# Four chained transformer layers: cross scores two rounds deep, the fourth layer's batches interleaved, a new start

## The chip, the cores and the metric

The kernel runs on one core of a Trainium2 chip. The time is device microseconds of one launch, as the median of several runs; the profile is of one further execution. PE is TensorE (matrix products and transposes), PEld its weight load, DVE VectorE, ACT ScalarE, POOL GpSimd, SP SyncE, which here issues most DMAs.

## What is computed

The input x is 4 batches of 512 tokens with 256 channels, in fp32. Four layers follow one another; each takes x and a condition vector and 64 context rows per batch. Cut to what matters:

```python
# layers 0, 1, 2   (16 heads of 16 channels, 64 context rows)
mod = silu(cond) @ w_ada + b_ada                    # 9, 6 and 6 vectors of 256
h = ln(x) * (1 + scale) + shift
x = x + gate * (self_attention(h) @ w_so + b_so)    # layer 0: windows of 128, shifted by 64
q = ln(x) [modulated in layer 0] @ w_q + b_q
x = x + [gate *] (cross_attention(q, context) @ w_co + b_co)   # layer 0: the 16 largest of 64 scores
h = ln(x) * (1 + scale) + shift
x = x + gate * (mlp(h))                             # SwiGLU, tanh-GELU, exact GELU
# layer 3
nx = ln(x) * gamma + beta
ev = softmax(nx @ Wq @ (context @ Wk).T / 16) @ (context @ Wv)
c = concat([nx, ev, cond])                          # 768 wide
pr = softmax(c @ router_W + router_b)               # 3 experts
routed = sum_e pr[e] * (silu(c @ e_w1[e] + e_b1[e]) @ e_w2[e] + e_b2[e])
g = sigmoid(silu(c @ gate_w1 + gate_b1) @ gate_w2 + gate_b2)
x = x + g * (routed @ out_w + out_b)
```

## The kernel before

x stays in on-chip memory (`x_all`) for the whole run. Layers 0 to 2 are twelve phases, `i = 4 * layer + batch`. A phase has a preparation (`prepare`: layer norm, transpose, `qk` products in four pieces, each split into a high and a low part and put to DRAM scratch, then `v`), a setup (keys and values of the cross attention, gate rows), a self attention (`core`: stacks loaded back from DRAM, score tiles and their row maxima, `keys`, exponentials, `weigh`, `heads`), and, for each half h of 256 tokens, a lane of dependent steps: `out_s`, residual, norm, `query`, four rounds of cross scores, `heads_x`, `out_x`, residual, norm, `up`, GELU, `down`, residual. The preparation of phase i+1 runs beside phase i.

The order of instructions on each engine is not written by hand there: a list scheduler (`Plan.orders`, L96 to L183) places stages one by one, by their estimated durations in `make_plan` (L191 on), by the length of the work that hangs on them, by a handicap per stage (`behind`) and by lanes whose order is fixed. Each engine then runs its list in that order and waits at semaphores, so a late operand holds up all that stands behind it on that engine.

One round of cross scores goes: `scores` on PE (L1131) → in layer 0, ACT copies them (`sc_ev`) and DVE takes out the 16 largest in eight-at-a-time steps (`top_max`, `top_more`, L1700 to L1706), in layers 1 and 2 DVE takes the row maximum (`smax`, L1690) → ACT exponentiates (`ex`) → PE transposes (`pT`, L1140) → ACT copies to `hid` (`px`, L1438) → the next round's `scores`. Scores and transposed probabilities of a half share one PSUM bank, so one round is in flight for each half.

The fourth layer is written out by hand, with one loop over the four batches: keys (L1244) and their product with Wq (L1250), on even batches the folding of the values of two batches through the experts' weights (L1229), transposes of the normed x (L964), scores (L1266), then 14 hidden blocks of 128 (L1277: two products over `hT`; L1279: one product of the transposed probabilities with the folded values, on the 64 partitions of that batch), router (L1296 to L1298), three experts (L1312), gate product (L970), transposes of the routed sum (L1334), out product (L970) and the residual on DVE (L1824 to L1826). Nothing of batch b+1 is issued before batch b is through on PE.

The beginning is written out too: PE forms the modulations of layers 0, 1 and 2 in a row (L948: 72, 48 and 48 products, each with 4 columns), DVE adds biases into `mod`, and SP writes all the gates to DRAM with 14 DMAs whose elements are single fp32 values scattered in `mod` (L729), ahead of the first `put` of the queries and keys (L740 to L743) on its queue. ACT issues layer 1's 17 weight loads right after the modulations.

## Time and profile before

| what | us |
|---|---|
| median of 3 runs | 2256.65 (2254.84 to 2262.45) |
| the profiled execution | 2235.25 |
| its span | 2233.5 |
| PE busy | 1881.2 (84%) |
| DVE busy | 1265.1 (57%) |
| ACT busy | 775.1 (35%) |
| POOL busy | 249.3 (11%) |
| first self-attention tile | 126.90 |
| first gate rows of the phases 1, 2, 3, 4, 5 fetched | 192.7, 343.6, 494.0, 644.6, 825.6 |
| last gate rows of phase 11 fetched | 1719.9 |
| last `down` of phase 11 ends | 1821.6 |

The profiled execution is 21.4 us below the median. Busy shares are averages over stages: the beginning, layer 0, layers 1 and 2, the last phase's tail and the fourth layer each have another limit. A phase's first gate rows (L774) are fetched when the phase before has added its self attention, its last ones when that phase is through, so these times mark the stages. Names in the rows are the program's buffers; `bank` is PSUM, and "hid", "probs", "work" serve several purposes. A fp32 product of 128x512 appears as two records.

### The profile page before, as it was taken

The page shows a single profiled execution, that of the slowest core. Times are in us where ns is not written, and L with a number is a line of the kernel's source. Part 1 is how long each engine was busy: PE and PEld are TensorE (multiplying, and loading weights), DVE is VectorE, ACT ScalarE, POOL GpSimd, SP SyncE. Part 2 cuts the span into 40 slices and gives each one's busy share as a digit, 9 for nine tenths or more (in the row PEclk, how much of TensorE's full clock was granted, in tenths as well). Part 3 has the DMA queues.
Part 4 walks back from the last instruction along what each step waited for, and adds up shares of the span by engine and source line. Part 5 has one row for each costly group of instructions (what it writes and reads, how often), then busy time and mean ns, then how long its engine had stood idle before and what let it go on. Part 6 is the DMA issues. An engine that isn't in the chain of part 4 may idle for free. (4 is left out here: it accounts for less than half of the span.)

```text
span 2233.5 us, 25582 instructions
## 1 busy us (share of the span) xinstructions
PE 1881.2 (84%) x9297; PEld 1137.7 (51%) x9297; DVE 1265.1 (57%) x3366; ACT 775.1 (35%) x1211; POOL 249.3 (11%) x395
## 2 busy tenths in 40 slices
PE   5367687778778789899999999999998869899988
PEld 5135465555534454454646454464645555555545
DVE  1047866976787847858585766768473521213122
ACT  0023333233234325545464544445454222212121
POOL 1012001111011002110111111020110010000000
PEclk9877798989989898999999999999999888999979
DMA  7654222204002104212130312414100010000000
GB/s 248 53 149 92 74 47 74 49 7 106 16 3 64 44 29 133 61 53 66 29 88 17 99 23 81 113 35 104 20 4 4 34 66 1 10 1 10 0 10 10
DMA packets 76277, 118.68 MB, mean 53 GB/s; under 512 B 15867, under 2 KB 35448, under 8 KB 75640
## 3 DMA queue, kind: packets, MB, share of 16 engines
q1 hardware_dynamic: 59073, 94.23, 17.2%
q10 hardware_dynamic: 17078, 22.82, 3.9%
q8 instruction: 74, 1.21, 0.2%
q14 instruction: 52, 0.42, 0.1%
HBM read 74.00 MB, written 39.87 MB: 51 GB/s over the span
## 5 line engine op out<-in xcount | busy, mean ns | idle before, releaser
L1413 ACT ACTIVATE probs<-bank 128x1024 f32<-128x1024 f32 x288 | 294.6, 1023 | 357.5 <-PE bank L1085 316.2
L1640 DVE TENSOR_REDUCE nm<-bank 128x2 f32<-128x1024 f32 x256 | 311.4, 1216 | 179.8 <-PE bank L1059 178.8
L1170 PE MATMUL bank<-hR_all,weights 128*128 128x256 f32 x1024 | 254.8, 398 | 36.5 <-DVE hid L1736 29.1
L1170 PEld LDWEIGHTS bank<-hR_all,weights 128*128 128x128 f32 x1024 | 193.6, 196 | 85.0 <-DVE hid L1736 39.9
L970 PE MATMUL bank<-weights,hid 128*128 128x256 f32 x832 | 190.8, 384 | 6.6 <-DVE xn L1807 4.4
L970 PEld LDWEIGHTS bank<-weights,hid 128*128 128x128 f32 x832 | 154.5, 190 | 36.5 <-issue 7.6
L1447 ACT ACTIVATE hid<-bank,vecs 128x256 f32<-128x256 f32 x192 | 84.0, 472 | 232.6 <-PE bank L1170 232.5
L1103 PE MATMUL bank<-probs,v_aug 128*32 128x512 f32 x1024 | 146.0, 644 | 21.5 <-ACT probs L1413 20.9
L1085 PE MATMUL bank<-q_stack,k_stack 64*128 64x512 f32 x512 | 130.4, 506 | 21.7 <-ACT probs L1413 16.6
L1807 DVE SCALAR_TENSOR_TENSOR xn<-bank,pr,xn 128x256 f32<-128x256 f32 x48 | 23.2, 484 | 195.9 <-PE bank L1312 195.1
L1059 PE MATMUL bank<-k_stack,q_stack 56*128 56x512 f32 x512 | 122.0, 472 | 14.4 <-DVE nm L1640 13.1
L996 PE MATMUL bank<-hT,weights 128*128 128x512 f32 x192 | 104.3, 670 | 30.9 <-DVE split L1605 29.7
L1085 PEld LDWEIGHTS bank<-q_stack,k_stack 64*128 64x128 f32 x512 | 50.2, 193 | 154.4 <-issue 113.0
L1674 DVE TENSOR_TENSOR bank<-bank,gate_rows 128x512 f32<-128x512 f32 x56 | 39.1, 698 | 142.9 <-PE bank L970 93.5
L1277 PE MATMUL bank<-hT,weights 128*128 128x512 f32 x224 | 118.9, 663 | 0.0
L1131 PE MATMUL bank<-k_bd,qT_all 128*128 128x512 f32 x192 | 113.8, 677 | 5.5 <-ACT hid L1438 5.4
L846 POOL TENSOR_SCALAR var_eps_r<-mv_r 128x2 f32<-128x2 f32 x48 | 11.9, 248 | 739.6 <-DVE mv_r L1582 738.7
L1059 PEld LDWEIGHTS bank<-k_stack,q_stack 56*128 56x128 f32 x512 | 49.9, 191 | 81.7 <-issue 50.0
L1438 ACT COPY hid<-bank 128x512 f32<-128x512 f32 x96 | 55.2, 584 | 100.8 <-PE bank L1140 100.8
L1730 DVE RECIPROCAL p_tm_all<-bank 128x256 f32<-128x256 f32 x48 | 84.0, 1750 | 3.9 <-PE bank L1151 3.5
L1140 PE MATMUL bank<-ident,p_tm_all 128*128 128x128 f32 x384 | 66.1, 302 | 21.7 <-DVE p_tm_all L1724 21.5
L1605 DVE SCALAR_TENSOR_TENSOR split<-bank,vecs,split 128x512 fp32r<-128x512 f32 x48 | 35.8, 746 | 84.9 <-ACT split L1392 84.5
(236 smaller groups left out, 2943.5 us busy)
## 6 DMA issues: line engine op xcount, KB each, us to landing
q_stack<-q_scratch SPq DMA_DIRECT2D x96, 192.0 KB, 4.6
k_stack<-k_scratch SPq DMA_DIRECT2D x96, 192.0 KB, 5.0
q_scratch<-split SPq DMA_DIRECT2D x24, 512.0 KB, 2.7
k_scratch<-split SPq DMA_DIRECT2D x24, 512.0 KB, 2.9
q_scratch<-split SPq DMA_DIRECT2D x24, 256.0 KB, 3.0
k_scratch<-split SPq DMA_DIRECT2D x24, 256.0 KB, 3.2
gate_rows<-gate_scratch SPq DMA_DIRECT2D x28, 128.0 KB, 2.9
q_stack<-m_rows SPq DMA_DIRECT2D x96, 32.0 KB
```

The lines of the kernel that those rows point to most:

```text
L970: i = mm(bank[:, bk, t * C:(t + 1) * C], lhs(k, 2 * h + t), rhs(k), start=(k == 0), stop=(k == kn - 1))
L996: ins = mm(bank[:, X, :], W[L]["qkv"][:, k, m * P:(m + 1) * P], hT[:, k, :], start=(k == 0), stop=(k == KC - 1))
L1059: ins = mm(bank[:, S + e, :], q_stack[rows[e], g, r, t * P:(t + 1) * P], k_stack[rows[e], g, r, :], start=True, stop=True)
L1085: ins = mm(bank[:, K + e, :], k_stack[rows[e], g, pair, c * P:(c + 1) * P], q_stack[rows[e], g, pair, :], start=True, stop=True)
L1103: ins = mm(bank[32 * j:32 * j + 32, O, :], v_aug[:, c, 4 * g + j, :], probs[:, j, :], start=(c == 0), stop=(c == KCH[L] - 1))
L1131: ins = mm(bank[:, R + h, :], qT[h][:, k, t * P:(t + 1) * P], k_bd[:, k, :, :], start=True, stop=(L != 2))
L1170: ins = mm(bank[:, R + h, e * HT:(e + 1) * HT], W[L]["m1"][:, k, m * P:(m + 1) * P], hR[h][:, k, :], start=(k == 0), stop=(k == KC - 1))
L1277: i = mm(bank[:, B + m % 4, :], lhs, hT[:, k, :], start=(k == 0), stop=False)
L1413: act(probs[:, 2 * pair:2 * pair + 2, :], bank[:, K:K + 2, :], ACT.Exp, scale=SCALE).then_inc(p_ok.sem, 1)
L1447: ins = act(hid[:, h, n, :], bank[:, R + h, e * HT:(e + 1) * HT], [ACT.Silu, ACT.Gelu_apprx_tanh, ACT.Gelu][L], bias=vecs[:, m:m + 1])
L1640: ins = V.tensor_reduce(nm[:, t, 4 * g + 2 * r:4 * g + 2 * r + 2], bank[:, S:S + 2, :], AX.X, ALU.max, negate=True)
L1730: link(V.reciprocal(sums, bank[:, R + h, HT:2 * HT]))
```

## The change

1. **Beginning.** The loads of the small vectors and of layer 0's modulation weights are split over the queues of SP and ACT; batch 0's x has a semaphore of its own. The modulations become planned stages: `ada(L)`, `mod(L)`, then `gate_T(L)`, in which PE transposes the gate columns of `mod` into rows of 4 partitions, `gate_ev(L)` (an ACT copy) and `gate_put(L)`, one DMA of 4 rows by 768 or 512 per layer in place of the 14. Layers 1 and 2 have their modulations after the first transposes and `qk` pieces of phase 0. Layer 1's weight loads on ACT's queue come after `ada(2)`.
2. **Cross scores.** `scores(n+1)` no longer waits for `px(n)` but for `px(n-1)` and the reading of its bank by `sc_ev(n)` or `smax(n)`; each half has two buffers for copied scores (`score_sb`) and, in layers 1 and 2, for probabilities (`p_turn`). In exchange `pT(n)` waits until `scores(n+1)` has been read out of the bank, too. The planner has new durations, SLACK 0.2 in place of 0.05, other handicaps for the top-k, and a table HOLD of 62 handicaps by engine, stage and layer.
3. **Fourth layer.** Keys of all four batches are formed at once; these, the first folded values and batch 0's norm, scores, softmax and router become stages of the planner's lane "Z", so that they can stand among the last phase's steps. In the loop, batch b+1's transposes, scores, softmax, transposed probabilities and router stand between the experts of batch b, and batch b's gate product, transposes of the routed sum and out product between the first hidden blocks of batch b+1. The folded product takes all 128 partitions; the other batch's 64 rows of the probabilities are zero. The last batch's sigmoid comes before its last expert. The output goes out in 4 DMAs per batch, the first after half 0.

PE has 5901 matmul instructions in place of 5911, DVE 2865 in place of 2874; ACT loads 48 function tables in place of 44 and issues 87 DMAs in place of 76, SP issues 464 in place of 482, POOL makes 60 copies in place of 76.

The core of the diff:

```diff
+HOLD = {
+    ("A", "ev_a", 0): 40, ("A", "ev_a", 1): -60, ("A", "ev_r", 1): -60, ("A", "ex", 1): -70, ("A", "exp", 2): -100,
...
+    ("V", "res", 0): 30, ("V", "top_max", 0): 55, ("V", "v", 0): -40, ("V", "v", 1): 30, ("V", "vx", 0): 50,
+}
+SLACK = 0.2
+BEHIND = [10.0, 60.0]
-SLACK = 0.05
-BEHIND = [20.0, 0.0]
...
-        for n in range(4):
-            p.add(ln, "PE", "scores", (i, h, n), 0.9 if L < 2 else 1.4, [("A", "px", i, h, n - 1) if n else ("A", "q", i, h), ("G", "kbd", i)] + ([("A", "px", i, 0, 3)] if STAGGER and L == 0 and h and n == 0 else []))
+        def scores(n):
+            free = [("A", "q", i, h), ("G", "kbd", i)] if n == 0 else [("A", "sc_ev", i, h, 0) if L == 0 else ("V", "smax", i, h, 0)] if n == 1 else [("A", "px", i, h, n - 2)]
...
+        def transposed(n):
+            p.add(ln, "PE", "pT", (i, h, n), 0.5, [("V", "top_mask", i, h, n) if L == 0 else ("A", "ex", i, h, n),
+                                                                            ("A", "px", i, h, 2) if n == 3 else ("A", "sc_ev", i, h, n + 1) if L == 0 else ("V", "smax", i, h, n + 1)])
             p.add(ln, "A", "px", (i, h, n), 0.48, [("PE", "pT", i, h, n)])
+        scores(0)
+        for n in range(4):
+            if n < 3:
+                scores(n + 1)
+            probabilities(n)
+            transposed(n)
...
+    for L in range(3):
+        p.add("Y", "PE", "ada", (L,), 15.0 if L == 0 else 10.0, [("S", "ada_load"), ("A", "gate_ev", 1)] if L == 2 else [("A", "gate_ev", 0)] if L else [])
+        p.add("Y", "V", "mod", (L,), 1.2 if L == 0 else 0.9, [("PE", "ada", L)])
+        p.add("Y", "PE", "gate_T", (L,), 0.4, [("V", "mod", L)])
+        p.add("Y", "A", "gate_ev", (L,), 0.8, [("PE", "gate_T", L)])
+        p.add("Y", "S", "gate_put", (L,), 0.8, [("A", "gate_ev", L)], lag=2.5)
...
-            for L in range(3):
-                for j in GATES[L]:
-                    gc = ADA_AT[L] + GATE_OF[L][j]
-                    for k in range(KC):
-                        sp.dma_start(gate_scratch[L, j].rearrange("b (k p) -> k p b", k=KC)[k], mod[:, gc + k, :],
-                                     allow_slow_non_contiguous=True).then_inc(d_gput, 16)
+            def gate_put(L):
+                sp.wait_ge(gT_ok, L + 1)
+                at_least(sp, d_gput, 16 * L)
+                n = len(GATES[L])
+                sp.dma_start(gate_scratch[L, :, 0:n, :], gate_tm[L][:, 0:n * C].rearrange("b (j c) -> b j c", c=C)).then_inc(d_gput, 16)
...
-                            i = mm(bank[:, B + m % 4, :], folded[own, m * P:(m + 1) * P], pT3[own, :], start=False, stop=True)
+                mm(bank[:, B + m % 4, :], vW[b // 2][:, m * P:(m + 1) * P], pT_of[b % 2], start=False, stop=True).then_inc(up_ps3.sem, 1)
```

SP's queue at the beginning, the order before: L722 are the last modulation weights, L729 the gate puts, L774 the gate rows of phase 0, L740 to L743 the first queries and keys.

```order
L722 DMA v_aug<-in_L_xcond_ada_w 128x1536
L729 DMA gate_scratch<-mod 128x4x1 x14
L774 DMA gate_rows<-gate_scratch 128x256 x3
L740 DMA q_scratch<-split 128x1024
L741 DMA q_scratch<-split 128x512
L743 DMA k_scratch<-split 128x2x512
```

And after (L818 is a gate put, L812 loads layer 2's modulation weights, L862 the gate rows, L828 to L831 queries and keys):

```order
L806 DMA hid<-in_L_xcond_W_mod 128x1536 x2
L818 DMA gate_scratch<-rest_all 4x768
L812 DMA weights<-in_L_xcond_ada_w 128x1536 x2
L862 DMA gate_rows<-gate_scratch 128x256 x3
L828 DMA q_scratch<-split 128x1024
L829 DMA q_scratch<-split 128x512
L818 DMA gate_scratch<-xn 4x512
L831 DMA k_scratch<-split 128x2x512
```

One put stands ahead of the first queries in place of 14, and layer 1's put stands between queries and keys.

PE in layer 0, a stretch of cross rounds, before: L1131 are scores, L1140 `pT`, L1170 `up`, L1100 `weigh`, L970 an output product.

```order
L970 MATMUL bank<-weights,hR_all 128x256 x4
L1140 MATMUL bank<-ident,p_tm_all 128x128 x4
L1131 MATMUL bank<-k_bd,qT_all 128x512
L1100 MATMUL bank<-probs,v_aug 32x128 x16
L964 MATMUL bank<-ident,xn 128x128 x4
L1170 MATMUL bank<-hR_all,weights 128x256 x8
L1140 MATMUL bank<-ident,p_tm_all 128x128 x4
L1170 MATMUL bank<-hR_all,weights 128x256 x4
L1131 MATMUL bank<-k_bd,qT_all 128x512
```

And after: L1238 are scores, L1253 `pT`, L1225 `up`, L1185 `keys`, L1169 transposes of maxima.

```order
L1225 MATMUL bank<-hR_all,weights 128x256 x4
L1185 MATMUL bank<-q_stack,k_stack 128x128 x8
L1169 MATMUL bank<-ident,nm_two 8x128 x4
L1238 MATMUL bank<-k_bd,qT_all 128x512
L1185 MATMUL bank<-q_stack,k_stack 128x128 x8
L1238 MATMUL bank<-k_bd,qT_all 128x512
L1253 MATMUL bank<-ident,p_tm_all 128x128 x4
```

Before, scores follow the transposes of the round ahead; after, two rounds of scores stand ahead of the transposes of the first.

PE in the fourth layer, between two batches, before: L1312 is the last expert, L970 the gate and the out product, L1334 transposes of the routed sum, L1244 and L1250 the keys, L964 transposes, L1266 scores, L1277 the next batch's first hidden blocks, L1289 its transposed probabilities.

```order
L1312 MATMUL bank<-weights,probs 128x256 x16
L970 MATMUL bank<-weights,hid 128x256 x8
L1334 MATMUL bank<-ident,xn 128x128 x8
L970 MATMUL bank<-weights,hT 128x256 x8
L1244 MATMUL bank<-ctx_two,weights 128x64 x4
L1250 MATMUL bank<-kxT,qT_all 128x64 x4
L964 MATMUL bank<-ident,xn 128x128 x8
L1266 MATMUL bank<-rest_all,hT 128x64 x8
L1277 MATMUL bank<-hT,weights 128x512 x4
L1289 MATMUL bank<-ident,p_one 128x128 x4
```

And after, around the last expert: L1442 are experts, L1390 the next batch's transposed probabilities, L1400 to L1402 the first of four groups of its router.

```order
L1442 MATMUL bank<-weights,hid 128x256 x16
L1390 MATMUL bank<-ident,p_one 128x128 x4
L1442 MATMUL bank<-weights,probs 128x256 x16
L1400 MATMUL bank<-weights,rest_all 128x3 x2
L1401 MATMUL bank<-v_aug,p_tm_all 128x3
L1402 MATMUL bank<-router_diag,ones_pair 128x3
```

After the last of these groups it goes on with the gate product (L1047), the next batch's hidden blocks (L1428, L1429) and this batch's transposes (L1460):

```order
L1047 MATMUL bank<-weights,hid 128x256 x8
L1428 MATMUL bank<-rest_all,weights 128x512 x2
L1429 MATMUL bank<-p_tm_all,v_aug 128x512
L1428 MATMUL bank<-rest_all,weights 128x512 x2
L1429 MATMUL bank<-p_tm_all,v_aug 128x512
L1460 MATMUL bank<-ident,xn 128x128 x8
```

The transposes, scores and softmax of the next batch have left the boundary; its router stands right behind the last expert, and hidden blocks stand between the gate product and the transposes.

## Rows read from the trace of the kernel before

**Rows 1.** Stage table (windows): start:end, length, busy us by engine, PEclk, DMA share, GB/s.

```profile
0.00:126.90 126.90, 55.72 (x201) 43.66 (x202) 17.55 (x47) 8.73 (x16) 13.40 (x44) 0.88 0.68 157
...
343.60:494.00 150.40, 117.11 (x692) 82.96 (x692) 112.36 (x511) 47.86 (x78) 19.87 (x28) 0.89 0.20 47
...
825.60:1720.00 894.40, 835.54 (x4378) 455.57 (x4376) 606.04 (x895) 430.31 (x640) 133.18 (x191) 0.97 0.24 60
1720.00:1821.60 101.60, 81.08 (x396) 57.54 (x397) 36.35 (x60) 26.59 (x49) 10.53 (x17) 0.87 0.06 20
1821.60:2233.50 411.90, 367.02 (x1237) 218.50 (x1235) 91.97 (x240) 85.98 (x156) 10.66 (x28) 0.90 0.04 14
```

**Rows 2.** Timeline of the beginning: start us, us, engine, line, operation, [idle before <-releaser].

```profile
22.16 15.49 PE L948 MATMUL bank<-cond_s,weights 128*128 128x4 f32 x72 [6.72 <-DMA weights<-in_L_xcond_w_ada]
...
62.61 35.17 SPq L729 DMA_DIRECT2D gate_scratch<-mod  x14
...
80.17 1.02 ACT L1378 ACTIVATE hT<-bank,mod 128x256 f32<-128x256 f32 x2 [15.95 <-issue]
...
83.62 3.75 PE L996 MATMUL bank<-hT,weights 128*128 128x512 f32 x4 [1.20 <-ACT hT L1378]
...
110.39 0.38 SPq L740 DMA_DIRECT2D q_scratch<-split  x1
...
117.13 0.37 SPq L743 DMA_DIRECT2D k_scratch<-split  x1
...
126.90 0.66 PE L1055 MATMUL bank<-k_stack,q_stack 56*128 56x128 f32 x8 [0.66 <-DMA k_stack<-k_scratch]
```

**Rows 3.** The page's costliest groups: busy us, mean ns | idle before, releaser.

```profile
L1605 DVE SCALAR_TENSOR_TENSOR split<-bank,vecs,split 128x512 fp32r<-128x512 f32 x48 | 35.8, 746 | 84.9 <-ACT split L1392 84.5
```

**Rows 4.** The DMA view of the gate puts, line 729.

```profile
DMA to landing us min/median/max: 9.5/15.1/27.7
```

**Rows 5.** The page's list of DMA issues: count, KB each, median us to landing.

```profile
q_stack<-q_scratch SPq DMA_DIRECT2D x96, 192.0 KB, 4.6
...
q_scratch<-split SPq DMA_DIRECT2D x24, 512.0 KB, 2.7
```

**Rows 6.** The chain that ended last, fourth layer, batch 0: start us, us, what.

```profile
1825.92 9.99 DMA weights<-in_L_xcond_e_w
...
1859.34 3.44 PE bank L1277 x8
...
1906.49 7.10 PE bank L1312 x32
...
1913.60 1.72 PE bank L1277 x4
1915.31 1.05 PE bank L1279 x2
1916.37 1.91 PE bank L1277 x4
```

**Rows 7.** Timeline of TensorE between batches 2 and 3, and at the end.

```profile
2118.85 3.72 PE L970 MATMUL bank<-weights,hid 128*128 128x256 f32 x16 [1.10 <-DVE xn L1807]
...
2134.59 2.16 PE L964 MATMUL bank<-ident,xn 128*128 128x128 f32 x8 [4.41 <-DVE xn L1586]
...
2223.32 3.72 PE L970 MATMUL bank<-weights,hT 128*128 128x256 f32 x16 [0.73 <-ACT hT L1508]
```

**Rows 8.** Windows of TensorE, fourth layer: length, busy us (instructions), PEclk, DMA share, GB/s.

```profile
1867.20:1877.40 10.20, 10.20 (x13) 0.50 0.00 0
...
2134.70:2145.00 10.30, 9.10 (x30) 0.57 0.00 0
...
2155.00:2172.00 17.00, 17.00 (x20) 0.53 0.00 1
```

**Rows 9.** DVE's waits in layer 0's second batch: us in total, times, longest.

```profile
DVE hid L1736 <- ACT hid L1447: 14.3, 10, 3.4
```

**Rows 10.** Timeline of the tail of phase 11, TensorE: a round of cross scores.

```profile
1767.80 1.12 PE L1131 MATMUL bank<-k_bd,qT_all 128*128 128x512 f32 x2 [0.68 <-ACT hid L1438]
```

More of the change, by code:

```diff
@@ L115, in add @@
         self.ops[key] = (us, list(after), lag, table, block)
-        self.behind[key] = behind
+        layer = layer_of(args[0]) if args else 3
+        self.behind[key] = behind + HOLD.get((engine, stage, layer), 0.0)
         self.lanes.setdefault((engine, lane), []).append(key)
@@ new lines, in probabilities @@
+        def probabilities(n):
+            if L == 0:
+                p.add(ln, "V", "top_max", (i, h, n), 1.82, [("A", "sc_ev", i, h, n), ("PE", "pT", i, h, n - 1)], behind=top)
+                for m in (1, 2, 3):
+                    p.add(ln, "V", "top_more", (i, h, n, m), 1.5, [], behind=top)
+            p.add(ln, "A", "ex", (i, h, n), 0.52, [("V", "top_max" if L == 0 else "smax", i, h, n)], table="exp")
+            if L == 0:
+                p.add(ln, "V", "top_mask", (i, h, n), 0.6, [("A", "ex", i, h, n)])
@@ new lines, in make_plan @@
+    p.add("Z", "A", "kx_all", (), 0.6, [("PE", "kx_all"), ("V", "v", last, 1)])
+    p.add("Z", "PE", "vT", (), 1.9, [("A", "exp", last, steps - 1, 1)])
+    p.add("Z", "A", "vT", (), 0.6, [("PE", "vT"), ("V", "heads", last, NQ - 1)])
+    for h in range(2):
+        p.add("Z", "V", "mom3", (0, h), 1.1, done)
+        p.add("Z", "G", "rstd3", (0, h), 1.1, [("V", "mom3", 0, h)])
+    for h in range(2):
+        p.add("Z", "V", "norm3", (0, h), 0.7, [("G", "rstd3", 0, h)])
+        p.add("Z", "PE", "tr3", (0, h), 0.6, [("V", "norm3", 0, h), ("V", "heads", last, NQ - 1) if h else ("V", "vx", last)])
+        p.add("Z", "A", "ev3", (0, h), 1.0, [("PE", "tr3", 0, h)])
@@ new lines, in make_plan @@
+    p.add("Z", "PE", "kq_all", (), 1.9, [("V", "wq"), ("A", "kx_all")])
+    p.add("Z", "A", "kq_all", (), 0.6, [("PE", "kq_all")])
+    p.add("Z", "PE", "fold", (0,), 2.0, [("A", "vT"), ("PE", "weigh", last, steps - 1)])
+    p.add("Z", "A", "fold", (0,), 0.6, [("PE", "fold", 0)])
+    p.add("Z", "PE", "sx3", (0,), 2.1, [("A", "kq_all"), ("A", "ev3", 0, 1)])
+    p.add("Z", "V", "max3", (0,), 1.0, [("PE", "sx3", 0), ("V", "heads", last, NQ - 1)])
+    p.add("Z", "A", "exp3", (0,), 2.1, [("V", "max3", 0)], table="exp")
@@ new lines, in _ @@
+            folded_values(0, 1, O)
+            folded_values(0, 2, X)
+            for b in range(NB):
+                for m in range(4, 2 * RC):
+                    hidden(b, m)
+                if b == 0:
+                    pe.wait_ge(vW_ok, 4)
+                    folded_values(1, 1, A)
+                    folded_values(1, 2, A + 1)
+                if b + 1 < NB:
+                    for h in range(2):
+                        tr3(b + 1, h)
+                expert(b, 0)
+                for m in range(2 * RC, 3 * RC):
+                    hidden(b, m)
+                if b + 1 < NB:
+                    sx3(b + 1)
+                hidden(b, NX * RC)
+                hidden(b, NX * RC + 1)
+                expert(b, 1)
+                if b + 1 < NB:
+                    pT_3(b + 1)
+                    expert(b, 2)
+                    router3(b + 1)
+                    gate3(b)
+                    hidden(b + 1, 0)
+                    hidden(b + 1, 1)
+                    to_out(b)
+                    hidden(b + 1, 2)
+                    hidden(b + 1, 3)
+                else:
+                    gate3(b)
+                    expert(b, 2)
+                    to_out(b)
+                out3(b)
@@ L1792, in _, with start_sum @@
+            def start_sum(b):
+                if b == 0:
+                    for h in range(2):
+                        wait(rT_in[h], NPH - 1, 2)
+                else:
+                    wait3(rT_ps3, b - 1, 2)
                 for e in range(NX):
```

933 lines of the change are left out of this document (538 added, 395 removed), and 11 rows, old and new, of the table HOLD.

## The prediction, made before any run of the changed kernel

> **What bounds the kernel now.** The stage table comes first [rows 1], because each stage has another limit. The beginning takes 126.9 us with PE busy for 55.7 of them: mostly waiting. A batch of layer 0 takes 150.4 us, PE busy 117.1 and DVE 112.4: neither is full, they wait for each other. From 825.6 to 1720 PE is busy 835.5 of 894.4 us at clock 0.97, so layers 1 and 2 are PE-bound. The last phase's tail has 101.6 us, 20.5 of them without PE. The fourth layer has 411.9 us, PE busy 367.0, granted clock 0.90: PE-bound, with gaps and slow stretches.
>
> The timeline of the beginning tells why [rows 2]: the first modulation ends at 22.2 + 15.5 = 37.7, but ACT modulates batch 0 only at 80.2, after 16.0 us of "issue", its own 17 weight loads. The first queries are ready near 83.6 + 3.75 and two splitting operations of 0.75 each (DVE's, [rows 3]; I take ACT's as equal), so at 89, and go to DRAM at 110.4, as the 14 gate puts hold SP's queue for 35.2 us from 62.6 on. A gate put takes 9.5 to 27.7 us to land [rows 4], a put of 512 KB 2.7 [rows 5]. In the fourth layer the chain is nearly all PE [rows 6], with waits at each boundary [rows 7] and stretches at half clock [rows 8].
>
> **The change part by part.** The sum is made against the profiled 2235.25; the median is 21.4 us (0.96%) above it.
>
> *Beginning: -57.* Modulation 0 still ends near 38. Transposes and modulation of batch 0 take 3.5 us (80.2 to 83.6 [rows 2]), so the first `qk` starts near 41.5, lasts 3.75 and splits in 1.5. Modulation 1 now stands behind it on PE: 48/72 of 15.5 = 10.3 us. The second `qk` then ends near 59.4, its split near 61, and from the keys' put to the first tile it is 126.9 - 117.1 = 9.8 us [rows 2]. That gives 70 instead of 127. Layer 0's and layer 1's gate put stand ahead of the keys on SP's queue. No row shows a put of 4 rows: between 2.7 us to landing (a large put, [rows 5]) and 9.5 to 15.1 (the old form, [rows 4]); I take the first, since whole rows replace single values; the other costs some 12 us where the first gate rows or the keys wait for it. The other unknown is whether loads of weights or x set the start: then the first tile comes near 95. Ends: -32 and -65. The 17 weight loads now lie on ACT behind modulation 2, beside batch 0's work, where ACT is busy 48 of 150 us [rows 1]; uncovered they cost their old 16.
>
> *Layer 0: -35.* DVE idles 150.4 - 112.4 = 38 us a batch [rows 1]; its longest entry is 14.3 us of waiting for ACT's SiLU [rows 9], which hangs on where PE's `up` stands. With two rounds in flight a half has scores ready when its top-k ends, and `up` can lie beside the other half's top-k. How much of 4 x 38 us is filled no row tells: nothing, or at most half (76), since PE is busy 117 of 150 too. I take a quarter, 35, as DVE's work itself is unchanged.
>
> *Layers 1 and 2: -15.* Idle PE is 894.4 - 835.5 = 59 us [rows 1]. A quarter again; ends +10 (the new handicaps could order it worse) and -40.
>
> *Tail of phase 11: -5.* Its 20.5 us of idle PE take in the fourth layer's first keys, fold, transposes, scores and router, some 18 us of PE that leave the fourth layer. A round there waits 0.68 for `px` before the next scores [rows 10]; 8 rounds give 5. Ends +8 and -12.
>
> *Fourth layer: -84.* PE work at full clock: a record of 512 columns takes 3.44 / 8 = 0.43 [rows 6]. A hidden block has six, so 2.58, but takes 1.91 + 1.05 = 2.96. Right after an expert its first part takes 1.72 = 4 x 0.43; a part that follows a 64-row product takes 1.91, and the 64-row product 1.05 instead of 0.86. So the rows make up to 0.38 a block a price of going between 128 and 64 rows: 0 to 56 x 0.38 = 21 us to win, and I take all of it, because of the 1.72. Blocks: 56 x 2.58 = 144.5. Experts: 12 x 7.10 = 85.2. Gate and out products: 8 x 3.72 = 29.8 [rows 7]. Folds, less the one now in the tail: about 24 records of 0.43, 10.4. For three batches the router, 4.4 (from 1859.34 + 3.44 [rows 6] to 1867.2 [rows 8]), and 28 short records at most like the 8 that took 2.16 at clock 0.57 [rows 7], so 0.15 each or less, 3.5: 23.7. Output transposes, 4 x 8 of these: 4.9. Sum 298.5. To it come half-clock stretches: behind batch 0's router the clock is 0.50 for 10.2 us [rows 8], 5.1 lost; three such, 15.3. The end: 1.10 + 0.73 of waits and 2233.5 - 2227.0 = 6.5 behind the last product [rows 7], 8.3. Boundaries, with hidden blocks over the old waits of 4.41 and 1.10 [rows 7]: 1.5 each, 4.5. Entry 1.5 instead of 9.99 for the weights [rows 6]. Total 328 against 411.9; ends -64 and -104. ACT and DVE, 86 and 92 busy of 412 [rows 1], cover the rest: four more table loads, the zeroed rows, the finer output DMAs.
>
> The Trainium skill, page "TensorEngine Tiling (Array Packing)", section "Tiling Modes", says that a change of the tiling mode drains TensorE. By it all 21 us of the blocks go; the rows bear it out with the 1.72 and the 1.91, though they show no such block on 128 rows throughout.
>
> Sum: -57 - 35 - 15 - 5 - 84 = -196, to 2039 in a profiled execution; 2256.65 - 196 = **2061** for the median.
>
> **Rivals.**
> (a) *The clock falls at each boundary too* (0.15). At batch 3's it is 0.57 for 10.3 us, and behind the router 0.53 for 17 [rows 8]: 4.4 + 8.0 = 12.4 lost instead of 5.1. Three times 7.3, with 1 us each for what then comes late: +25, 2086. For it: short transposes and 3-column router products stand just there. Against: PE had also idled 4.41 us there, and no longer does.
> (b) *The 0.38 us a block stay* (0.10): +21, 2082. Against: the 1.72.
> (c) *Loads or the new serial steps set the start* (0.12), first tile at 95: 2086.
> (d) *Half of DVE's waits in layer 0 go* (0.15): -76 instead of -35, 2020.
> (e) *Slower* (0.02). `pT(n)` now also waits until the next round's scores are read, and all behind it on PE's in-order queue waits too: 72 such waits (12 phases, 2 halves, 3 rounds). To cancel 196 us each must cost PE 2.7 us; at 3.4, the longest of DVE's waits [rows 9], they cost 245: 2306. Against: the present wait is 0.68 [rows 10], and other phases' work stands between.
> (f) *Nothing reaches the end* (0.01), every gain taken up by the next wait: 2257. Against: the beginning is in series with all else.
>
> **How the numbers follow.** The forecast as it stands has 0.38; the last 0.07 go to several rivals at once. The ends beside the terms are +25/-8 for the start, +35/-41 for layer 0, +25/-25 for layers 1 and 2, +13/-7 for the tail and +20/-20 for the fourth layer; being largely independent they make some 50 either way. Spread over the cases: 2035 to 2088, 0.52; 2005 to 2035, 0.16; 2088 to 2110, 0.13; under 2005, 0.09; 2110 to 2250, 0.07; (f) and (e) 0.03. The range 2005 to 2110 holds 0.81. A measurement of this kernel can tell about 0.3% (7 us) from no change; faster by more than that 0.97, within it 0.01, slower 0.02.
>
> **What would show it.** The first tile near 70, with gate puts landing within a few us and no ACT "issue" ahead of the first modulation. Layer 0's batches near 141 us, with the SiLU row of DVE's waits smaller. The fourth layer some 328 us from the last `down`, hidden blocks 2.58 apart, no PE gap over 1.5 at boundaries, clock near 0.5 once per batch, behind the router. I am wrong if `pT` heads PE's waits, if blocks stay at 2.96, or if the first tile comes after 95.

## The result, and the profile after

The changed kernel takes 2033.11 us (median of 4 runs, 2031.13 to 2038.23) against 2259.55 for the one before in the same comparison (2254.84 to 2262.53): a ratio of 0.9003, 95% interval 0.8977 to 0.9029. Forecast were 2061, and 2005 to 2110 as the range. The profiled execution took 2031.13 us, span 2029.3, mean granted clock 0.943.

A correction to the table of times before: 343.6, 494.0, 644.6 and 825.6 are the times at which the phases 0 to 3 are through, not the first gate rows of the phases 2 to 5. As marks of the stages they serve as they stand; layer 0 ends at the last of its 24 gated residual sums, at 824.1, and the twelve phases at 1821.7. The 72, 48 and 48 products of the modulations are records, two to a product: 36, 24 and 24 products. And modulation 1 of the changed kernel stands ahead of the first `qk` piece, not behind it.

The stage table of the changed kernel, cut at the first tile, the end of layer 0, of phase 10, of phase 11 and the end (columns as in [rows 1]):

```profile
0.00:71.30 71.30, 44.40 (x211) 36.35 (x211) 18.45 (x47) 10.27 (x20) 13.35 (x44) 0.89 0.73 241
71.30:728.30 657.00, 528.35 (x3066) 343.92 (x3067) 514.97 (x2122) 227.37 (x353) 81.72 (x120) 0.89 0.26 62
728.30:1606.70 878.40, 840.71 (x4429) 461.93 (x4428) 607.08 (x900) 428.35 (x643) 130.53 (x186) 0.99 0.24 60
1606.70:1718.10 111.40, 99.86 (x472) 73.84 (x470) 40.91 (x86) 28.33 (x64) 11.29 (x17) 0.83 0.05 18
1718.10:2029.30 311.20, 299.64 (x1088) 197.66 (x1088) 82.51 (x202) 79.55 (x130) 5.55 (x12) 0.97 0.06 19
```

Two stages of the kernel before, cut in the same way (the others are in [rows 1], cut at most 1.5 us elsewhere):

```profile
126.90:824.10 697.20, 540.31 (x3082) 362.15 (x3086) 511.83 (x2122) 223.39 (x351) 81.53 (x115) 0.88 0.22 54
...
1718.50:1821.70 103.20, 82.47 (x407) 57.82 (x400) 37.70 (x62) 26.77 (x49) 10.53 (x17) 0.87 0.06 20
```

| stage | before, us | forecast | after, us | change |
|---|---|---|---|---|
| to the first tile | 126.9 | -57 | 71.3 | -55.6 |
| layer 0 from there | 697.2 | -35 | 657.0 | -40.2 |
| layers 1 and 2, to the end of phase 10 | 894.4 | -15 | 878.4 | -16.0 |
| phase 11's tail | 103.2 | -5 | 111.4 | +8.2 |
| fourth layer | 411.8 | -84 | 311.2 | -100.6 |
| span | 2233.5 | -196 | 2029.3 | -204.2 |

What is to be seen: the fourth layer has 299.6 us of PE in 311.2, at clock 0.97 instead of 0.90. Its first hidden block starts 1.6 us into the stage (1719.65) instead of 31.9 (1853.63). The tail has 17.4 us more PE time (99.9 instead of 82.5) and grew by 8.2, at clock 0.83 instead of 0.87. Layer 0 has 12 us less PE time, and DVE nearly the same (515 instead of 512 us) in 40 us less. The clock of the first stage is too high in both kernels: the traces hold no clock record ahead of 41.9 us here and 92.2 before, and the views count such a stretch as 1.00 (see `mods_first`).

The medians moved by 226 us, the profiled spans by 204. The difference lies in the kernel before, whose first profile was faster than all its listed runs (below, `before_again`). Against its second profile the five stages change by -59.2, -51.2, -11.5, -6.6 and -100.5, -229.0 in all, so the tail's sign hangs on which of the two one takes.

The beginning of the changed kernel, its timeline:

```profile
23.80 15.36 PE L1062 MATMUL bank<-cond_s,weights 128*128 128x4 f32 x72
...
40.21 1.02 ACT L1555 ACTIVATE hT<-bank,mod 128x256 f32<-128x256 f32 x2 [15.79 <-PE bank L1041]
...
42.53 7.88 PE L1062 MATMUL bank<-cond_s,hid 128*128 128x4 f32 x48 [0.28 <-ACT rest_all L1541]
42.57 0.27 SPq L818 DMA_DIRECT2D gate_scratch<-rest_all  x1
...
44.40 1.38 SPq L862 DMA_DIRECT2D gate_rows<-gate_scratch  x3
...
50.27 3.76 PE L1099 MATMUL bank<-hT,weights 128*128 128x512 f32 x4
...
55.61 0.32 SPq L828 DMA_DIRECT2D q_scratch<-split  x1
...
60.59 0.37 SPq L831 DMA_DIRECT2D k_scratch<-split  x1
...
71.35 1.12 PE L1158 MATMUL bank<-k_stack,q_stack 56*128 56x128 f32 x8 [4.58 <-DMA k_stack<-k_scratch]
```

ACT no longer waits 16 us for its own DMA issues: it modulates at 40.2, as soon as PE and DVE have delivered. The gate rows of layer 0 leave at 42.6 and are read back from 44.4 on. Modulation 1 stands ahead of the first product, which starts at 50.3; the first queries go out at 55.6 instead of 110.4, the first tile starts at 71.35 instead of 126.90 [rows 2].

VectorE's waits in layer 0, before (us in total, times, longest):

```profile
DVE hid L1736 <- ACT hid L1447: 37.4, 29, 3.4
DVE bank L1674 <- PE bank L970: 21.7, 8, 6.7
...
DVE top L1700 <- ACT hR_all L1429: 18.2, 15, 4.8
```

and after:

```profile
DVE hid L1968 <- ACT hid L1627: 46.6, 30, 3.1
...
DVE bank L1909 <- PE bank L1047: 8.4, 7, 1.7
...
DVE top L1934 <- ACT hR_all L1608: 3.1, 2, 2.6
```

The wait of the top-k for scores fell from 18.2 to 3.1 us, that of the gated residual for its product from 21.7 to 8.4. The wait for ACT's SiLU, which the prediction wanted to see shrink, grew from 37.4 to 46.6.

The fourth layer, TensorE's timeline behind the last expert of batch 0:

```profile
1793.92 0.58 PE L1402 MATMUL bank<-router_diag,ones_pair 3*128 3x3 f32 x2
1795.26 5.92 PE L1047 MATMUL bank<-weights,hid 128*128 128x256 f32 x16 [0.76 <-DVE lg L2026]
1801.02 1.88 PE L1428 MATMUL bank<-rest_all,weights 128*128 128x512 f32 x4
1802.74 1.02 PE L1429 MATMUL bank<-p_tm_all,v_aug 128*128 128x512 f32 x2
1803.59 1.88 PE L1428 MATMUL bank<-rest_all,weights 128*128 128x512 f32 x4
...
1806.17 1.04 PE L1460 MATMUL bank<-ident,xn 128*128 128x128 f32 x8
```

Here are the last router product, the gate product with its only wait, 0.76, hidden blocks at 1801.02 and 1803.59, so 2.57 apart, and the transposes of the routed sum behind them. No other wait of PE stands at this boundary. The clock in four windows (length, PE busy, PEclk):

```profile
1791.00:1801.10 10.10, 9.34 (x39) 0.66 0.00 0
1866.00:1876.60 10.60, 9.84 (x43) 0.68 0.00 0
1942.00:1952.10 10.10, 9.34 (x41) 0.66 0.01 2
1646.00:1671.00 25.00, 22.82 (x84) 0.59 0.00 0
```

The first three are the boundaries: 0.66 to 0.68 over some 10 us, which is 6.8 us at 0.50, the lower of the clock's two levels (1.2 of 2.4 GHz), so 3.4 us lost at each. It falls towards the end of the router and is low through the wait and most of the gate product. The fourth is the tail of phase 11, where batch 0's router now stands: 0.59 over 25 us.

### The profile page after: what moved, and what is told of

Same layout as the page of the kernel before. It is cut to its first block and busy times, and to the rows that moved or that the text cites. A ratio compares the mean times of both kernels' runs of the same rounds, so it can differ in the third digit from the quotient of the medians.

```text
span 2029.3 us, 25681 instructions
## 1 busy us (share of the span) xinstructions
PE 1813.0 (89%) x9263; PEld 1113.7 (55%) x9263; DVE 1263.9 (62%) x3356; ACT 773.9 (38%) x1210; POOL 242.4 (12%) x379
## 3 DMA queue, kind: packets, MB, share of 16 engines
q1 hardware_dynamic: 51533, 93.02, 18.2%
## 5 line engine op out<-in xcount | busy, mean ns | idle before, releaser
L1283 PE MATMUL bank<-hR_all,weights 128*128 128x256 f32 x1024 | 260.9, 402 | 29.8 <-DVE hid L1968 24.2
L1047 PE MATMUL bank<-weights,hid 128*128 128x256 f32 x832 | 197.1, 392 | 6.2 <-DVE hid L1968 3.3
L1047 PEld LDWEIGHTS bank<-weights,hid 128*128 128x128 f32 x832 | 158.4, 195 | 39.2 <-issue 11.8
L1206 PE MATMUL bank<-probs,v_aug 128*32 128x512 f32 x1024 | 140.8, 623 | 9.8 <-ACT probs L1592 9.1
L1188 PE MATMUL bank<-q_stack,k_stack 64*128 64x512 f32 x512 | 124.8, 484 | 9.4 <-ACT probs L1592 6.7
L1238 PE MATMUL bank<-k_bd,qT_all 128*128 128x512 f32 x192 | 112.9, 673 | 4.5 <-ACT hid L1618 3.8
L1099 PE MATMUL bank<-hT,weights 128*128 128x512 f32 x192 | 103.8, 667 | 2.7 <-DVE split L1840 2.0
L1962 DVE RECIPROCAL p_tm_all<-bank 128x256 f32<-128x256 f32 x48 | 84.0, 1751 | 17.0 <-PE bank L1264 16.7
L1618 ACT COPY hid<-bank 128x512 f32<-128x512 f32 x96 | 55.6, 583 | 98.3 <-PE bank L1253 98.2
L996 POOL TENSOR_TENSOR x_all<-x_all,bg_rows 128x512 f32<-128x512 f32 x56 | 70.9, 1277 | 25.5 <-DVE xn L1817 15.4
L1571 ACT ACTIVATE split<-bank,vecs 128x512 fp32r<-128x512 f32 x48 | 32.9, 684 | 83.8 <-PE bank L1099 48.0
L1047 PE MATMUL bank<-weights,hR_all 128*128 128x256 f32 x192 | 53.6, 428 | 12.5 <-DVE hR_all L1963 12.5
```

The costliest lines, as they stand in the source:

```text
L1047: i = mm(bank[:, bk, t * C:(t + 1) * C], lhs(k, 2 * h + t), rhs(k), start=(k == 0), stop=(k == kn - 1))
L1099: ins = mm(bank[:, X, :], W[L]["qkv"][:, k, m * P:(m + 1) * P], hT[:, k, :], start=(k == 0), stop=(k == KC - 1))
L1188: ins = mm(bank[:, K + e, :], k_stack[rows[e], g, pair, c * P:(c + 1) * P], q_stack[rows[e], g, pair, :], start=True, stop=True)
L1206: ins = mm(bank[32 * j:32 * j + 32, O, :], v_aug[:, c, 4 * g + j, :], probs[:, j, :], start=(c == 0), stop=(c == KCH[L] - 1))
L1238: ins = mm(bank[:, R + h, :], qT[h][:, k, t * P:(t + 1) * P], k_bd[:, k, :, :], start=True, stop=(L != 2))
L1283: ins = mm(bank[:, R + h, e * HT:(e + 1) * HT], W[L]["m1"][:, k, m * P:(m + 1) * P], hR[h][:, k, :], start=(k == 0), stop=(k == KC - 1))
```

## The experiments

All are edits of the changed kernel. Its stages and those of the variants, by the profile of each (us), with the median of all runs:

| kernel | first tile | layer 0 | layers 1, 2 | phase 11 | fourth layer | median |
|---|---|---|---|---|---|---|
| before | 126.9 | 697.2 | 894.4 | 103.2 | 411.8 | 2259.55 |
| after | 71.3 | 657.0 | 878.4 | 111.4 | 311.2 | 2033.11 |
| rows64 | 73.2 | 660.3 | 876.1 | 111.0 | 332.1 | 2053.73 |
| serial4 | 74.4 | 653.3 | 880.4 | 106.0 | 344.1 | 2066.07 |
| router_between | 74.8 | 659.2 | 876.1 | 110.8 | 300.3 | 2023.13 |
| scatter_puts | 96.0 | 659.5 | 879.0 | 113.7 | 311.3 | 2064.87 |
| mods_first | 88.1 | 651.8 | 878.6 | 111.3 | 311.2 | 2046.85 |
| one_round | 74.5 | 726.2 | 906.5 | 117.1 | 313.4 | 2137.48 |
| no_handicaps | 71.2 | 649.4 | 910.4 | 121.1 | 311.5 | 2064.82 |
| one_round_plain | 74.5 | 725.0 | 883.8 | 127.5 | 308.8 | 2113.37 |
| one_round_costs | 73.7 | 718.0 | 886.9 | 112.9 | 308.7 | 2101.27 |
| hold12 | 74.5 | 687.8 | 877.4 | 107.8 | 311.2 | 2060.79 |
| best | 73.7 | 686.1 | 877.5 | 109.9 | 301.8 | 2050.04 |
| before_again | 130.5 | 708.2 | 889.9 | 118.0 | 411.7 | 2259.32 |

Stages that an edit leaves alone lie within some 4 us of the changed kernel's (the first tile 71.2 to 74.8, layer 0 653.3 to 660.3), in phase 11 within 5.4, so smaller differences say nothing. Each row is one profile.

### rows64: the folded product on 64 rows again

```diff
-                mm(bank[:, B + m % 4, :], vW[b // 2][:, m * P:(m + 1) * P], pT_of[b % 2], start=False, stop=True)
+                own = slice((b % 2) * S2, (b % 2 + 1) * S2)
+                mm(bank[:, B + m % 4, :], vW[b // 2][own, m * P:(m + 1) * P], pT_of[b % 2][own, :], start=False, stop=True)
```

> The changed kernel, but each hidden block's folded product takes only its own batch's 64 rows again. Theory (going between 128 and 64 rows costs 0.38 us a block): blocks 2.96 us apart instead of 2.58, fourth layer 56 x 0.38 = 21 us longer, 2033 + 21 = 2054. Rival (the old 2.96 came of something else, such as the old order of loads): blocks stay at 2.58, time within 3 us of 2033.

Measured: 2053.73 us, fourth layer 332.1 instead of 311.2, +20.9. Two rows of its TensorE timeline:

```profile
1860.05 1.98 PE L1428 MATMUL bank<-rest_all,weights 128*128 128x512 f32 x4
1861.96 1.12 PE L1430 MATMUL bank<-p_tm_all,v_aug 64*128 64x512 f32 x2
```

From 1860.05 to 1861.96 the 128-row part takes 1.91 us again, against 1.72 (1801.02 to 1802.74) with 128 rows throughout, and the product on 64 rows 1.06 (1861.96 to 1863.02, where the next expert starts) against 0.85. The price of going back and forth is 0.37 to 0.40 us a block, shown by itself. Part of it falls on what follows the 64-row product: an expert behind one takes 7.01 us from start to start (1863.02 to 1870.03), one behind 128-row transposes 6.91 (1870.46 to 1877.37). The Trainium skill, page "TensorEngine Tiling (Array Packing)", section "Tiling Modes", says that a change of tiling mode drains TensorE; the 20.9 us agree with that, though no row shows the drain itself.

### serial4: the fourth layer batch by batch

On PE, and alike on ACT and DVE:

```diff
-                if b + 1 < NB:
-                    for h in range(2):
-                        tr3(b + 1, h)
                 expert(b, 0)
...
+                expert(b, 2)
+                gate3(b)
+                to_out(b)
                 out3(b)
+                if b + 1 < NB:
+                    for h in range(2):
+                        tr3(b + 1, h)
+                    sx3(b + 1)
+                    pT_3(b + 1)
+                    router3(b + 1)
+                    for m in range(4):
+                        hidden(b + 1, m)
```

> The changed kernel, but in the fourth layer nothing of batch b+1 (transposes, scores, softmax, transposed probabilities, router, first hidden blocks) is issued before batch b's out product; 128 rows, the early preparation of batch 0 and all else stay. Theory (overlap hides the chain of softmax, transposes and residual sum): each of three boundaries gets its waits back, the old 1.1 + 0.7 + 4.4 + 1.2 us and the softmax chain of some 5 that hidden blocks used to cover, and half-clock stretches behind them: 10 to 18 us each, 2063 to 2087. Rival (only the idle PE of the old boundaries counts): 7.4 each, 2055.

Measured: 2066.07 us, fourth layer +32.9, so 11 us a boundary: the theory's lower end, not the rival's 7.4. The chain of waits there (start us, us, what):

```profile
1794.05 1.94 ACT rest_all L1543 x4
...
1798.74 1.30 ACT p_one L1664 x8
...
1810.16 3.71 PE bank L1425 x4
1813.87 1.71 PE bank L1426 x2
```

Modulated transposes (1.94), the softmax (1.30 and its neighbours) and the others lie open, and the first hidden block behind the router takes 3.71 + 1.71 us instead of 1.72 + 0.86: it runs at half clock (0.50 from 1805 to 1816).

### scatter_puts: the old form of the gate puts

```diff
-                sp.dma_start(gate_scratch[L, :, 0:n, :], gate_tm[L][:, 0:n * C].rearrange("b (j c) -> b j c", c=C)).then_inc(d_gput, 16)
+                for n, j in enumerate(GATES[L]):
+                    gc = ADA_AT[L] + GATE_OF[L][j]
+                    for k in range(KC):
+                        sp.dma_start(gate_scratch[L, :, n, k * P:(k + 1) * P].rearrange("b p -> p b"), mod[:, gc + k, :],
+                                     allow_slow_non_contiguous=True).then_inc(d_gput, 16)
```

> The changed kernel with each layer's gate put as 6 or 4 DMAs of single scattered values instead of one DMA of 4 rows, at the same places of the queue. Theory (the form of the put matters: 35.2 us of queue for 14 were 2.5 us each, and 15 us to landing): 6 of them hold the queue 15 us and the gate rows wait for their landing ahead of the first queries, 4 more before the keys: first tile at 90 to 105 instead of 71, time 2053 to 2068. Rival (only the place mattered, or the 17 weight loads on ACT): first tile within 5 us of 71, time within 6 us of 2033.

Measured: 2064.87 us, first tile at 96.0. Its timeline of the beginning:

```profile
42.46 3.94 SPq L820 DMA_DIRECT2D gate_scratch<-mod  x6
...
62.27 1.80 SPq L865 DMA_DIRECT2D gate_rows<-gate_scratch  x3
64.16 0.39 SPq L831 DMA_DIRECT2D q_scratch<-split  x1
...
78.38 0.36 SPq L834 DMA_DIRECT2D k_scratch<-split  x1
...
96.00 1.12 PE L1161 MATMUL bank<-k_stack,q_stack 56*128 56x128 f32 x8 [13.10 <-DMA k_stack<-k_scratch]
```

The six issues themselves take only 3.9 us of SP's queue, not 15. What costs is the landing: the gate rows wait for it until 62.3, some 16 us behind the last put, and the queries stand behind them on the same queue; the keys then go out 14.2 us behind the queries instead of 5, as ACT's second split waits until 76.83 for the queries' put, issued just ahead of four scattered puts, where in the changed kernel it runs at 59.04, 3.4 us behind that put. So the form matters as forecast, by its landing and by the order of one queue. Time and first tile lie in the theory's ranges.

### mods_first: all modulations ahead of the first product

```diff
-("A", "load", L - 1, WEIGHT_LOADS[L - 1] - 1) if i in (NB, 2 * NB) and c == 0 else None])
+("A", "load", L - 1, WEIGHT_LOADS[L - 1] - 1) if i in (NB, 2 * NB) and c == 0 else None, ("A", "gate_ev", 2) if i == 0 and c == 0 else None])
```

> The changed kernel, but the first query and key products of phase 0 wait until the modulations of layers 1 and 2 are formed and their gates copied. Theory (later planning of two modulations takes them off the way to the first tile): modulation 1 already stands ahead of the first product in the changed kernel, so only modulation 2's 5.7 us at full clock (up to 10 at half) and the wait for its weights count: first tile at 80 to 90, time 2042 to 2052. Rival (PE waits for the splitting and the puts anyway): first tile within 4 us of 71, time within 6 us of 2033.

Measured: 2046.85 us, first tile at 88.1, both within the theory's ranges. TensorE's timeline:

```profile
42.77 10.41 PE L1062 MATMUL bank<-cond_s,hid 128*128 128x4 f32 x48
...
56.68 10.40 PE L1062 MATMUL bank<-cond_s,weights 128*128 128x4 f32 x48 [0.67 <-ACT xn L1543]
...
88.09 0.66 PE L1158 MATMUL bank<-k_stack,q_stack 56*128 56x128 f32 x8 [0.90 <-DMA k_stack<-k_scratch]
```

Both modulations take 10.4 us here; in the changed kernel's profile they took 7.9 and 5.7. For modulation 1 that is not the order: it stands behind the same transposes in both (42.77 and 42.53), and it takes 10.4 in nine of the other variants too, as in `router_between`, whose beginning is the changed kernel's:

```profile
42.86 10.40 PE L1062 MATMUL bank<-cond_s,hid 128*128 128x4 f32 x48
```

What differs is the clock. Two windows of the changed kernel within modulation 1 (length, PE busy and records, PEclk):

```profile
42.50:45.30 2.80, 2.77 (x25) 1.00 0.54 142
45.50:50.20 4.70, 4.70 (x24) 0.50 0.83 314
```

A record takes 0.11 us at 1.00 and some 0.2 at 0.50 (the last 24, from 45.23 on, take 5.18 us, 0.216 each). In `mods_first` it takes 10.41 / 48 = 0.217, and the first clock record of its trace, a rise, comes only at 70.6, behind both modulations: they ran at the pace of the lower level, whatever the view shows for that stretch. In the changed kernel's profile the clock rose at 41.9, in `no_handicaps` (7.3 us) at 42.6, in the other variants at 57 us or later. Later planning is worth 16.7 us at the first tile by these two profiles; 2.5 of them are modulation 1's clock. Against the 73.2 to 74.8 of the variants whose modulation 1 took 10.4 and whose puts and modulations are the changed kernel's, it is 13 to 15, which agrees with the 14 at the end. That layer 0 is 5 us shorter does not come of modulation 2, which ends at 63.1 in the changed kernel, ahead of the first tile; `serial4`, which leaves layer 0 alone, has it 4 us shorter too.

### one_round, no_handicaps, one_round_plain, one_round_costs: who wins layers 0 to 2

`one_round`:

```diff
-                    wait(sx_sb[h] if L == 0 else sx_max[h], i, n)
-                    wait(px_ok[h], i, n - 1)
+                    wait(px_ok[h], i, n)
...
-                if n < 3:
-                    wait(sx_sb[h] if L == 0 else sx_max[h], i, n + 2)
-                else:
-                    wait(px_ok[h], i, n)
```

and the same in the planner's rules. `no_handicaps` has `HOLD = {}`, `SLACK = 0.05`, `BEHIND = [20.0, 0.0]`; `one_round_plain` has both edits; `one_round_costs` also before's durations in the planner.

> The changed kernel with one round of cross scores in flight for each half again (scores wait for the copy of the round before, the transposes no longer wait for the next round), all handicaps kept. Theory (two rounds in flight make the 56 us won between the first tile and the last phase): layer 0 loses 25 to 40 us, layers 1 and 2 10 to 20, time 2070 to 2095. Rival (the new handicaps and durations of the planner make it): within 10 us of 2033. A third: the handicaps were made for two rounds, and with one round the order is worse than before's: over 2100.

> The changed kernel with an empty table HOLD, SLACK 0.05 and BEHIND 20, 0 as before; two rounds in flight stay. Theory (two rounds make the gain): at most 15 us lost, below 2050. Rival (the handicaps make it): 40 us or more lost between the first tile and the last phase's tail, 2073 and up.

> One round of cross scores in flight and no handicaps (HOLD empty, SLACK 0.05, BEHIND 20, 0): layers 0 to 2 as before in their rules, with the new start and the new fourth layer. Theory (two rounds in flight make the gain of layer 0, handicaps that of layers 1 and 2): layer 0 690 to 705 us from the first tile, layers 1 and 2 885 to 905 to the last phase, time 2080 to 2105. Rival (the new durations in the planner are part of it): layer 0 under 670.

> The variant with one round and no handicaps, and with all of before's durations in the planner too. Theory (the new durations alone, without the two rounds, order layer 0 worse): layer 0 back at 690 to 705 us from the 725 with the new durations, time 2080 to 2095. Rival (something else in the new phases costs layer 0 its 28 us: the modulations formed inside phase 0, the weight loads on ACT, the clock): layer 0 stays over 715.

Measured: 2137.48, 2064.82, 2113.37 and 2101.27 us. `no_handicaps` lies between its theory and its rival. For `one_round` the third case came: its waits of VectorE in layer 0 show what two rounds had taken away.

```profile
DVE bank L1901 <- PE bank L1044: 30.8, 12, 5.6
...
DVE top L1926 <- ACT rest_all L1600: 18.9, 6, 6.4
```

The top-k waits 18.9 us for the copied scores again, and the residual 30.8 for its product. Layer 0 in `one_round_plain`, and in `no_handicaps`:

```profile
74.50:799.50 725.00, 556.86 (x3082) 371.23 (x3086) 512.03 (x2121) 222.57 (x351) 82.23 (x115) 0.85 0.23 55
```

```profile
71.20:720.60 649.40, 523.10 (x3034) 354.62 (x3038) 506.78 (x2118) 214.47 (x343) 80.02 (x115) 0.90 0.25 61
```

With handicaps, the second round wins 69 us in layer 0 (726.2 to 657.0) and 28 in layers 1 and 2 (906.5 to 878.4). Without them it wins 76 in layer 0 (725.0 to 649.4) but loses 27 in layers 1 and 2 (883.8 to 910.4). The handicaps, with two rounds in flight, win 32 in layers 1 and 2 and cost 8 in layer 0, little more than layer 0 differs without an edit. So the -16 of layers 1 and 2 is the sum of two larger effects, and layer 0's -40 that of some -70 and a loss: with one round and no handicaps it takes 725 us, 17 to 28 longer than before (697.2 and 708.2). The theory for the last two runs gave 690 to 705 and falls; of the rivals, that of `one_round_costs` (over 715) came. The new durations are 7 of the loss (718.0). PE's idle time in layer 0 is 168.1 us in `one_round_plain` (725.0 - 556.9) against 156.9 and 153.4 in the two profiles of the kernel before, so 11 to 15 us of the loss are waiting, and the rest is PE busy for longer at clock 0.85, as in the second of these profiles. What it waits for stays open.

### router_between: the router's products spread

```diff
             def expert(b, e, between=None):
...
                     if t % 2:
                         ins.then_inc(ex_out3.sem, 1)
+                    if between is not None and t < 2:
+                        router3(between, (2 * t, 2 * t + 1))
...
-                    expert(b, 2)
-                    router3(b + 1)
+                    expert(b, 2, b + 1)
```

On DVE `lg3(b + 1)` moves between the two halves of `add_expert(b, 2, h)`.

> The changed kernel with the next batch's router products cut into four groups that stand between the token tiles of the last expert (two behind the first, two behind the second), and VectorE reading the router ahead of the last half of the expert sum. Theory (the clock falls because of 4 us of 3-column products in a row, and falls less when they are spread): per boundary 2.3 us of the gate product, about 1 of the router and 0.8 of waiting go: 8 to 13 us, 2020 to 2025. Rival (their number decides, not their neighbours): the clock falls all the same, only the 0.8 us wait goes, 2030 to 2033.

Measured: 2023.13 us (2021.47 to 2025.04), ratio to before 0.8966, interval 0.8924 to 0.9007; fourth layer 300.3, -10.9. Time lies in the theory's range. Its runs lie below all of the changed kernel's, though the intervals of the two ratios overlap. The clock of TensorE at the three boundaries, from the last expert to the gate product:

```profile
1787.00:1801.00 14.00, 14.00 (x77) 1.00 0.00 1
1862.00:1876.00 14.00, 14.00 (x64) 1.00 0.00 0
1936.00:1951.00 15.00, 15.00 (x63) 1.00 0.00 1
```

It stays at 1.00 with the same products in other places. VectorE's changed order cannot be the reason: in the changed kernel the clock falls at 1793.0, while the router still runs, ahead of the wait of 0.76 that this order takes away. `best`, with the same edit, has no low stretch at the three boundaries either, `hold12`, without it, one of 6.8 us at each. The rival falls. This is the fastest version that was run.

### hold12 and best: what was meant to beat it

> The changed kernel with the handicaps of layer 0 taken out of the table HOLD, those of layers 1 and 2 kept, as are SLACK 0.2 and BEHIND 10, 60. With no handicaps at all, layer 0 took 649 us instead of 657. Theory (layer 0's handicaps cost time, those of layers 1 and 2 win it): layer 0 at 645 to 655, layers 1 and 2 at 875 to 885, time 2020 to 2030. Rival (SLACK and BEHIND made the difference in layer 0): layer 0 at 655 to 680, 2033 to 2055.

> Both together and one more: layer 0's handicaps out, the router in groups between the last expert's tiles, and batch 0's router, in the tail of phase 11, as four stages that the planner places one by one. If the effects add up: 2033 - 11 - 8 and 3 to 8 less in the tail, where the clock was 0.59 for 25 us behind the router: 2006 to 2012. If layer 0's handicaps turn out to be needed: 2017 to 2035.

`hold12` takes the 22 handicaps of layer 0 out of HOLD, `best` adds `router_between` and cuts batch 0's router in the planner into four stages. Measured: 2060.79 and 2050.04 us. Layer 0 rose to 687.8, though it takes 649.4 with no handicap, SLACK 0.05 and BEHIND 20, 0: taking out layer 0's handicaps alone is a loss. `hold12` lies beyond its rival's ranges (655 to 680, 2033 to 2055), on its side, `best` beyond both of its own; the constants were not changed alone. The effects don't add up. The fourth layer's did, 301.8. Cutting the tail's router did not help:

```profile
1660.00:1690.00 30.00, 30.00 (x131) 0.66 0.00 1
```

In this window, with the anchors' 4-column products, transposes and the four router groups close together, the clock is 0.66, and phase 11 took 109.9 us, no less than 107.8 in `hold12`.

### before_again: where the 21 us between profile and median lie

> The kernel before, unchanged, for a second profile: its unprofiled runs stand at 2245 to 2270 us with a mean clock of 0.901 to 0.913, the profile of the rows at 2235 with 0.916. Theory (the 21 us between profile and median are clock, not waiting): span 2245 to 2268, clock 0.90 to 0.91, the extra time in layers 0 to 2 with PE at a lower clock and the same idle time. Rival (it is the start, the gate puts landing late): first tile after 135.

Measured: 2259.32 us, span of the profile 2258.3 at clock 0.904. Layer 0 and the tail of phase 11:

```profile
130.50:838.70 708.20, 554.79 (x3082) 372.59 (x3086) 512.36 (x2123) 223.59 (x351) 81.52 (x115) 0.85 0.22 53
1728.60:1846.60 118.00, 95.78 (x407) 64.23 (x401) 37.70 (x63) 26.17 (x49) 10.53 (x17) 0.75 0.05 17
```

Layer 0 is 11.0 us longer than in the first profile and the tail 14.8, the start 3.6; layers 1 and 2 are 4.5 shorter and the fourth layer is equal. In the tail PE is busy 95.8 us instead of 82.5 with the same 407 records, at clock 0.75 instead of 0.87, and its idle time is as before (22 and 21 us): all clock. In layer 0, PE is busy 14.5 us longer at 0.85 instead of 0.88. So the theory holds for layer 0 and the tail: in these two stages the clock differed between two executions of the same kernel, and the first, at 0.916, was above that of any run listed with the variants (0.901 to 0.913). The changed kernel's own runs lie at 0.940 to 0.944. Measured against this second profile, its span is 229 us shorter, as the medians say (226).

## Why the prediction was right, and where it was not

- **Beginning, -57 forecast, -55.6 measured.** The first tile came at 71.35, against 70. Part of that is luck: in the variants where modulation 1 took 10.4 us, as forecast (10.3), and not 7.9, and nothing else changed at the start, the tile comes at 73.2 to 74.8. The form of the gate puts is worth 24.7 by the profiles (`scatter_puts`; 21 to 23 against those variants), the later planning 16.7 (`mods_first`; 13 to 15). If the two add up, which was not tried, the rest is the weight loads on ACT and the other moves, not tried alone. Two details were off: modulation 1 stood ahead of the first `qk` instead of behind it, so that the first queries left at 55.6 and not near 47; and a put of rows could be read back after 1.8 us, below the 2.7 that was taken as its lower bound.
- **Layer 0, -35 forecast, -40.2 measured.** "A quarter" of DVE's waiting was the right size with a wrong reason: the SiLU wait did not shrink; the waits for scores and for residual products did. The second round alone is worth some 70, of which the rest of the change gives part back. Against the second profile of the kernel before it is -51.2, and the forecast is 16 too small.
- **Layers 1 and 2, -15 forecast, -16.0 measured.** The size is chance: without the handicaps the second round would have cost 27 us there.
- **Tail of phase 11, -5 forecast, +8.2 measured against the first profile, -6.6 against the second.** The step that failed is "its 20.5 us of idle PE take in ... some 18 us": idle fell only to 11.5, so 9 us of it were filled, and the rest lengthens the stage. That -6.6 is near the forecast says little, as the second profile's tail ran at clock 0.75. From the router of batch 0 on the changed kernel's tail has a clock of 0.59 over 25 us; the prediction counted half-clock stretches for three batches and none here. That the router is the cause is not shown: the kernel before, without a router there, had 0.75 to 0.87 in this stage, and `best`, with the router cut up, won nothing.
- **Fourth layer, -84 forecast, -100.6 measured.** The 128 rows gave 20.9 of the forecast 21, the blocks stand 2.57 apart. The overlap gave 32.9 by `serial4`. If the two add up, most of the remaining 47 lies at the entry, where the first hidden block starts 30 us sooner; no run undoes that alone. What was mis-sized: an expert costs 6.91 (1782.71 to 1789.62), not 7.10, and a gate or out product 3.45 (2006.24 to 2009.69), not 3.72: some 4 us over all. A row's duration overlaps with the product that follows; and the old expert, 7.01 from start to start (1906.42 to 1913.43), held a part of the price of the 64-row product ahead of it, which the blocks' 21 us counted already. Besides, the clock costs 3.4 a boundary instead of 5.1; boundaries have one wait of 0.76 instead of 1.5. A slip of the sum weighs little: 28 short records of 0.15 are 4.2 us, not 3.5.
- **The median.** The sum was right to 8 us on the profile it was made for, by errors that cancel: 17 too small in the fourth layer, 13 too large in the tail. That it missed the median by 28 is mostly that profile: it stood 21 us below the median, and the prediction took the whole distance over to the changed kernel, whose profile stands 2 us below its own.
- **Rivals.** (a) did not come, there is one stretch of 6.8 us at half clock a boundary, begun in the router; (b) is excluded by `rows64`; (c) did not come; (d) neither, though the second round by itself would have brought that much; (e) did not come: PE's wait for `pT`'s operand in layer 0 fell from 21.5 to 8.8 us in place of rising.

## What to carry to other kernels

A product on 64 rows between products on 128 was not cheaper here but dearer, and zero rows were the cheaper way to fill it (20.9 us over 56 blocks). A step of many short products may be worth spreading among long ones: the router, 4.9 us in a block, left the clock low for 6.8. A second round in flight paid in layers 1 and 2 only with an order made for it, so rules and order have to be tried together. And one profile of a kernel can stand 1% off its median by its clock alone, so gains by stage should be read from more than one.

## What the runs showed that had not been expected

- The router's 16 short products (32 records) follow each other without a gap in the trace, and yet the clock falls within them (0.66 over 10 us); in groups of 16 records between 256-column products it stays at 1.00. No idle time between records stands ahead of this fall.
- Modulation 1, at the same place, took 10.4 us in ten variants and 7.3 to 7.9 in two profiles, by when the clock first rose; ahead of the first clock record of a trace the views show 1.00, and the pace of the records tells otherwise.
- Taking layer 0's handicaps out made it 31 us longer when two other constants stayed; without any handicap and with before's constants it was 8 us shorter.
- Two profiles of the same kernel before, 2233.5 and 2258.3 us, differ mainly in two stages, by the clock of TensorE.
